# Dense matmuls of a scan kernel on four column tiles of 32 instead of the whole array

### What does this kernel compute?

```python
z = sigmoid(einsum('bld,ed->ble', x, Wg) + bg)           # gate projection
def step(h, inp):
    x_t, z_t = inp
    pred_x = h @ Wr.T + br                               # 1024x1024, in every one of 2048 steps
    h_new = decay_factor * h + one_minus * (z_t * (x_t - pred_x))
    return h_new, h_new
...
y = layernorm(ys) @ Wo.T + bo
x = x + ga * y
h = modulated_layernorm(x)
h = gelu(qat_lora_linear(h, W_fc, b_fc, A_fc, B_fc))     # 1024 -> 4096, first layer
x = x + gb * qat_lora_linear(h, W_proj, b_proj, A_proj, B_proj)   # 4096 -> 1024, second layer
```

### Which lines change?

Each matmul of the gate projection, of both feed-forward layers and of the filler becomes four, one for each column tile: a quarter of the stationary operand's columns, the same moving operand, and 32 partitions of the same output. Order, waits and operands in memory stay. The output projection, the transposes and the LoRA products are as before.

```diff
@@ gate_z_tensor
         for k in range(KC):
-            mm = te.matmul(ps_f[:, (e % 2) * 512:(e % 2) * 512 + 256],
-                           wgT[:, k * D + e * 128:k * D + (e + 1) * 128], actG[:, k * 256:(k + 1) * 256],
-                           start=(k == 0), stop=(k == KC - 1))
+            for q in range(4):
+                mm = te.matmul(ps_f[32 * q:32 * q + 32, (e % 2) * 512:(e % 2) * 512 + 256],
+                               wgT[:, k * D + e * 128 + 32 * q:k * D + e * 128 + 32 * q + 32],
+                               actG[:, k * 256:(k + 1) * 256], start=(k == 0), stop=(k == KC - 1))
@@ fc_tensor
-        o = ps_f[:, (j % 2) * 512:(j % 2) * 512 + 256]
+        o = (j % 2) * 512
         for k in range(KC):
-            te.matmul(o, wring[:, (n % NR) * D + k * 128:(n % NR) * D + (k + 1) * 128],
-                      actT[:, k * 256:(k + 1) * 256], start=(k == 0), stop=False)
-        te.matmul(o, bfcT[:, j * 128:(j + 1) * 128], sfc[:], start=False, stop=True).then_inc(s_fmm, 1)
+            for q in range(4):
+                w0 = (n % NR) * D + k * 128 + 32 * q
+                te.matmul(ps_f[32 * q:32 * q + 32, o:o + 256], wring[:, w0:w0 + 32],
+                          actT[:, k * 256:(k + 1) * 256], start=(k == 0), stop=False)
+        for q in range(4):
+            mm = te.matmul(ps_f[32 * q:32 * q + 32, o:o + 256], bfcT[:, j * 128 + 32 * q:j * 128 + 32 * q + 32],
+                           sfc[:], start=False, stop=True)
+        mm.then_inc(s_fmm, 1)
@@ proj_tensor
         for b in range(NB):
             for hh in range(2):
-                mm = te.matmul(ps_p[:, (2 * b + hh) * 512:(2 * b + hh + 1) * 512],
-                               h3[:, j * 256 + b * 128:j * 256 + (b + 1) * 128],
-                               wring[:, (n % NR) * D + hh * 512:(n % NR) * D + (hh + 1) * 512],
-                               start=(j == 0), stop=False, skip_group_check=True)
+                for q in range(4):
+                    t0 = j * 256 + b * 128 + 32 * q
+                    mm = te.matmul(ps_p[32 * q:32 * q + 32, (2 * b + hh) * 512:(2 * b + hh + 1) * 512],
+                                   h3[:, t0:t0 + 32],
+                                   wring[:, (n % NR) * D + hh * 512:(n % NR) * D + (hh + 1) * 512],
+                                   start=(j == 0), stop=False, skip_group_check=True)
...
@@ spare_tensor
         for i in range(6):
-            te.matmul(ps_sc[:, o:o + 256], wgT[:, i * 128:(i + 1) * 128], wrT[:, i * 256:(i + 1) * 256],
-                      start=True, stop=True, skip_group_check=True)
+            for q in range(4):
+                te.matmul(ps_sc[32 * q:32 * q + 32, o:o + 256], wgT[:, i * 128 + 32 * q:i * 128 + 32 * q + 32],
+                          wrT[:, i * 256:(i + 1) * 256], start=True, stop=True, skip_group_check=True)
```

More of the change, by code:

```diff
@@ L1137, in proj_tensor @@
                 for hh in range(2):
-                    mm = te.matmul(ps_p[:, (2 * b + hh) * 512:(2 * b + hh + 1) * 512],
-                                   spr[:, b * 128:(b + 1) * 128], bprT[:, hh * 512:(hh + 1) * 512],
-                                   start=False, stop=True, skip_group_check=True)
+                    for q in range(4):
+                        mm = te.matmul(ps_p[32 * q:32 * q + 32, (2 * b + hh) * 512:(2 * b + hh + 1) * 512],
+                                       spr[:, b * 128 + 32 * q:b * 128 + 32 * q + 32],
+                                       bprT[:, hh * 512:(hh + 1) * 512],
+                                       start=False, stop=True, skip_group_check=True)
         mm.then_inc(s_pmm, 1)
```

### What did one profiled run look like?

How to read it: one execution, slowest core, us unless ns; L and a number is a source line. 1 busy time by engine, 2 the same in 40 slices (tenths; PEclk the granted TensorE clock), 3 DMA queues, 4 the chain that set the end, 5 groups by cost and what they waited for, 6 DMA issues and landing times.

```text
span 5191.3 us, 202341 instructions; the slowest of 8 cores (5161.6 to 5191.3 us)
## 1 busy us (share of the span) xinstructions
PE 4416.9 (85%) x81180; PEld 2802.7 (54%) x81180; DVE 2705.2 (52%) x10871; ACT 1374.6 (26%) x2136; POOL 1278.1 (25%) x2672
## 2 busy tenths in 40 slices
PE   6758877888989898888989898888989898988976
PEld 2235554655556564655556565656555565656543
DVE  1457755555555555555555555555555555555510
ACT  1020256222222232222132322222222222322033
POOL 1121223213141313223141313222131313132112
PEclk9789999999999999999999999999999999999988
DMA  7224366130403122131403122221304031221244
GB/s 218 79 82 131 108 197 174 53 106 25 126 27 98 61 71 78 54 98 33 122 23 112 47 81 78 59 84 49 110 23 128 27 98 61 70 82 54 88 141 148
DMA packets 227346, 454.64 MB, mean 88 GB/s; under 512 B 55664, under 2 KB 56304, under 8 KB 223280
## 3 DMA queue, kind: packets, MB, share of 16 engines
q1 hardware_dynamic: 221312, 416.14, 26.2%
q0 software_dynamic: 5104, 25.55, 1.7%
HBM read 407.56 MB, written 33.55 MB: 85 GB/s over the span
## 4 chain that ended last, share of the span: by engine, by line
PE 61%; DVE 15%; issue 7%; DMA 4%; DVEq 3%; ACT 3%; POOLq 1%; ACTq 0%; POOL 0%; SPq 0%
PE ps_sc L1008 38%; PE ps_f L1108 9%; DVE s_tp L740 8%; PE ps_p L1131 8%; DVE y_s L743 5%; DMA xg<-x 2%; PE ps_p L1073 2%; DVEq L746 2%; PE ps_f L1034 2%; PE ps_f L1110 1%; PE ps_f L1076 1%; DVE s_dec L732 1%; DMA h<-W_fc 1%; ACT sfc L922 1%; DVEq L741 1%
## 5 line engine op out<-in xcount | busy, mean ns | idle before, releaser
L1008 PE MATMUL ps_sc<-wrT,y_s 128*2 128x256 bf16 x65504 | 2167.1, 273 | 549.0 <-DVE y_s L743 478.8
L1008 PEld LDWEIGHTS ps_sc<-wrT,y_s 128*2 128x2 bf16 x65504 | 1465.0, 84 | 1287.2 <-issue 1142.4
L740 DVE STREAM_TRANSPOSE s_tp<-ps_sc 128x256 f32<-128x256 f32 x2047 | 920.5, 450 | 1401.6 <-PE ps_sc L1008 1379.1
L560 POOL TENSOR_SCALAR y_fm<-y_s 128x16 bf16<-128x16 bf16 x2048 | 528.9, 259 | 3286.3 <-DVE y_s L743 3246.1
L743 DVE TENSOR_TENSOR_SCAN y_s<-s_tp,s_cst 128x16 bf16<-128x16 f32 x4094 | 650.3, 200 | 162.3 <-issue 13.5
L1155 PE MATMUL ps_sc<-wrT,wgT 128*128 128x256 bf16 x4656 | 645.2, 275 | 0.6 <-issue 0.6
L1108 PE MATMUL ps_f<-actT,wring 128*128 128x256 bf16 x4096 | 535.5, 275 | 20.0 <-ACT sfc L922 16.2
L736 DVE TENSOR_TENSOR s_cst<-s_dec,uv_st 128x32 f32<-128x32 f32 x2047 | 449.7, 220 | 162.1 <-issue 11.2
L732 DVE TENSOR_TENSOR s_dec<-y_s,dec 128x32 f32<-128x32 bf16 x2047 | 434.7, 212 | 183.1 <-issue 10.3
L1131 PE MATMUL ps_p<-wring,h 128*128 128x512 bf16 x2048 | 528.5, 385 | 1.5 <-DMA wring<-wqpr_h 1.3
L1155 PEld LDWEIGHTS ps_sc<-wrT,wgT 128*128 128x128 bf16 x4656 | 392.6, 98 | 210.5 <-issue 174.1
(11 more groups left out here) (186 smaller groups left out, 2545.3 us busy)
## 6 DMA issues: line engine op xcount, KB each, us to landing
wring<-wqfc_h SPq DMA_DIRECT2D x512, 256.0 KB, 2.9
wring<-wqpr_h SPq DMA_DIRECT2D x512, 256.0 KB, 2.9
h<-W_fc SPq DMA_DIRECT2D x64, 512.0 KB, 4.0
h<-W_proj SPq DMA_DIRECT2D x64, 512.0 KB, 3.8
wmodf<-wmod POOLq DMA_DIRECT2D x24, 1024.0 KB, 7.1
xg<-x SPq DMA_DIRECT2D x32, 512.0 KB, 4.0
x<-x SPq DMA_DIRECT2D x32, 512.0 KB, 3.4
out<-x SPq DMA_DIRECT2D x32, 512.0 KB, 3.0
```

Source lines behind the costliest of these rows:

```text
L560: gp.tensor_scalar(y_fm[:, h0:h0 + 16], y_s[:, 32 * (t % 4) + 1:32 * (t % 4) + 32:2], 1.0, None, op0=ALU.mult).then_inc(s_hist, 1)
L740: ve.transpose(s_tp[:, 16:272], ps_sc[:, o:o + 256])
L1008: mm = te.matmul(ps_sc[32 * j:32 * j + 2, o:o + 256], y_s[:, yk:yk + 17:16], wrT[:, k * D + 256 * j:k * D + 256 * (j + 1)], start=(k == 0) ...
```

### How fast was the old version?

| | |
|---|---|
| time, median of 2 | 5187.35 us (5182.22 to 5192.48) |
| profiled execution | 5192.81 us, span 5191.3 us |
| TensorE matmul busy | 4416.9 us (85%), 81180 matmuls |
| TensorE weight loads busy | 2802.7 us (54%) |
| VectorE busy | 2705.2 us (52%) |
| scan matmuls (L1008) | 2167.1 us busy, 549.0 us idle before, mostly for the state (L743) |
| first layer (L1108), filler (L1155) | 535.5 us and 645.2 us busy |
| mean granted clock, cores | 0.975 to 0.979 |

### What was predicted before the run?

The prediction took the scan step's chain through VectorE, not TensorE's throughput, as the bound: 5187 us + 0, with a few us for more instruction traffic, gave 5190 us, range 5150 to 5275.

### Did it help?

Run time went up by 2.0%.

The changed kernel takes 5301.55 us (median of 11 runs) against 5205.09 us (10 runs of the kernel before, measured beside it): ratio 1.0205, 95% interval 1.0177 to 1.0233. It is slower, by about 2% (the interval leaves open on which side of 2%), and above the range of 5150 to 5275 us that was given. The profiled execution spans 5293.6 us, against 5191.3 us.

The account below looks back on a forecast made before the run.

Parts of the forecast that it names:

- the added matmuls and weight loads as free if the loads hide: Tiled units: 37,000 added matmuls and loads hide behind rounds of 0.11 us, so feed-forward units keep their length; 5187 us + 0.
- a few us for more instruction traffic: Whole kernel: the only cost added to 5187 us + 0, for the extra instructions, a few us.
- a step waits on VectorE's chain, not on TensorE's throughput: Scan steps: scan matmuls, transpose, scan and matmul start set about 2.12 us; 0.3 us more TensorE work costs nothing.
- the passages between tiles and the whole array: Scan steps: switching between tiled and whole-array matmuls costs at most some 0.25 us, inside the VectorE wait; gain about zero.
- The way to slower that was named: Dense layers: 32-column loads don't hide, a round takes 0.15 us, total about 5275 us; chance of over 2% slower 0.17.

### Why was the prediction wrong?

**The main cause.** TensorE ran out of instructions. It receives them in blocks of 256, and the traces show that with the change a first-layer step uses 139 (64 for the scan, 72 for the layer, three waits for semaphores) where it used 85. At 2.12 us a step a block lasts 256 / 139 x 2.12 = 3.90 us; it lasted 6.4 us before. A next block is there only after some 4.2 us: its packet starts 1.77 us after the current block's first instruction, takes 0.98 us, and its instructions begin 1.41 us after its end. The difference shows as stops at block boundaries, 256 instructions apart: the times from one start to the next at that place sum to 209.3 us against 43.5 us before (each counted as at most 1.5 us; some of it in time that was idle anyway). Blocks that begin within 1.65 us of the end of their own packet went from 36 to 344. With the first layer alone put back to whole-array matmuls, and everything else of the change kept, the kernel took 5212.27 us, ratio 1.0001; with the first layer alone changed, 5320.68 us, ratio 1.0205, the whole loss. That the number of instructions does it without column tiles, and column tiles without many instructions do not, was shown three times: the first layer with each matmul cut into four whole-array ones of 64 columns took 5288.95 us (1.0133) with stops at the same place, the first layer on two column tiles of 64, with 103 instructions a step, took 5217.32 us (1.0024), and a filler of nine tiled rounds made 90 steps take 218.42 us where nine whole-array matmuls with the same TensorE work took 196.31 us. The cut into 64 columns lost less than the four tiles with equally many instructions (1.0133, interval 1.0071 to 1.0194, against 1.0205, interval 1.0155 to 1.0255). The intervals overlap, but the stops differ in size too (114.8 against 185.0 us at the block boundary); where that comes from is open.

The Trainium skill, "Advanced Engine Details and Errata", section "ISA Cache", names 128 KB for TensorE, a cache line of 16 KB, that is 256 instructions, and "Only 2 cache lines!". The packets of this case agree on the size (16,384 bytes, 256.2 instructions each). A transfer that starts once per block, 1.77 us into the one before, and a block that begins 1.41 us after its own packet's end, are how two lines would look; more lines, held ready, are seen nowhere in these traces. The Trainium skill, "Runtime: NRT & Kernel Launch", section "Instruction fetch mechanics", calls the cost of crossing a boundary mostly hidden. The traces agree where a block lasts 6.4 us, as in the first layer of the kernel before; at 5.4 us (two column tiles of 64) it is hidden in part, and where the work would use a block up in 3.90 us they differ.

**The step that failed.** The prediction took the added matmuls and weight loads as free if the loads hide, so that the feed-forward units keep their length, and gave "a few us for more instruction traffic". That term was mis-sized: on core 2 the 448 first-layer steps took 81.9 us more and the tail 14.5 us, of 93.2 us in all. As traffic on the DMA it is indeed small (the packets' share of the engines' span is 1.2%); as a rate against the step it was never set. The profile of the kernel before gave half of that sum: 651 packets for 162,360 matmuls and weight loads, so some 249 of these in each, and 136 of them in a tiled first-layer step of 2.12 us. How soon a next packet can be had is read from the traces of the changed kernel.

**That a step waits on VectorE's chain, not on TensorE's throughput: right for an undisturbed step alone.** Such a first-layer step is 2.12 us before and after, and a filler of nine whole-array matmuls instead of six leaves the filler step at 2.22 us in the mean. But with the stops TensorE became what many first-layer steps wait for, and their mean went from 2.18 to 2.36 us.

**That the passages between tiles and the whole array cost something, and inside the wait: right.** The layer starts 0.87 us after the scan's matmuls instead of 0.98 us, 0.11 us earlier in each such step, and the undisturbed step did not get shorter. The Trainium skill, "TensorEngine Tiling (Array Packing)", section "Key Properties", says that a change of the tiling mode drains TensorE; the 0.11 us agree with that.

**The way to slower that was named did not happen.** Loads of 32 columns were to make a round 0.15 us. They take 97 ns and hide: a round is 0.87 / 8 = 0.11 us. The forecast had a slow outcome with the wrong mechanism, which by its sum would have hit the gate projection and the second layer too. They did not get slower: the steps with a gate projection unit alone summed to 255.0 us before and 251.5 us after, and the second layer's to 1019.4 us and 1014.2 us, since at 98 instructions in a step there a block lasts 256 / 98 x 2.12 = 5.5 us.

**The size.** The range ended at 5275 us, and 5301.55 us was measured. The kernel before itself has a median of 5205.09 us over ten runs, where the range was built on 5187.35 us from two; but 5187.35 x 1.0205 = 5294 us lies outside too, so the missed term alone decides.

### What carries over to other kernels?

Count the instructions that TensorE takes per microsecond before splitting matmuls: here the supply gave about 256 in 4.2 us, some 60 per us, and a stage at 139 in 2.12 us (66 per us) stalled, while the changed kernel's filler in the first chunk, at 113 in 2.12 us (53 per us), did not get slower. Where gate projection units and filler steps alternate, blocks follow each other every 4.46 us (57 per us), and 9 of 117 end in a stop of over 0.2 us. Lower rates are not quite free either: the first layer on two column tiles of 64, at 49 per us, took 19.8 us more in its 448 steps. Weight loads count like matmuls, so four tiles of 32 columns cost four times the instructions for the same columns. The mark in a profile is idle time of TensorE put down to "issue" inside an unrolled group of matmuls, at a distance of 256 instructions, with the packets of the instruction queue closer together.

### What did the runs show of the hardware that was not expected?

The supply of instructions has a latency that hardly depends on the kernel: where a block begins after a stop, its first instruction starts 1.4 us after its packet has ended (medians for the first layer: 1.40 us in the changed kernel, 1.44 us with whole-array matmuls of 64 columns), and the packet takes 1.0 to 1.2 us. What varies is its start after the block before began: in the median 1.77 us in the changed kernel's first layer, 2.03 us in the first chunk of the tiled filler of nine, 0.90 us in the filler steps of the changed kernel. What sets this was not tried. Stops also occur, rarely, when blocks last longer: in the kernel before, 15 blocks that begin within 1.65 us of their packet's end do so after a stop of over 0.3 us, and with two tiles of 64, where blocks last 5.4 us, 69.2 us stand at the block boundary, where the kernel before has 43.5 us.

Four matmuls of 128x64 on the whole array, each with its own load of 128x128 weights, started (2492.52 - 2491.58) / 32 = 0.029 us apart. Matmuls of 256 columns start 0.11 us apart, which is 0.0275 us for 64 columns, so the load of the whole array, whose record lasts 98 ns, hides nearly whole even behind 64 columns.
